# Two weight loads issued earlier in the mixer, and the last two chunks' weight and bias of the second norm moved to VectorE

## What was changed

The first two piece loads, with the wait in front of them, are issued at the top of step 8, ahead of the next weight load and of the stores of the finished block. In the drain, the weight and bias passes of the last two chunks are done by VectorE, right ahead of the reduction that reads them, and no longer by GpSimd.

```diff
             for it in range(N):
                 blk, j = it // PAIRS, it % PAIRS
+                s = it - FIRST
+                if s == 0:
+                    sp.wait_ge(S["lo_cut"], PAIRS * FILLS + 2 * KD)
+                    load_part(0)
+                    load_part(1)
                 if it >= PAIRS - 2 and it + 2 < N:
                     load_weights(it + 2)
...
                 if it + 1 < N:
                     spread_decay(it + 1)
-                s = it - FIRST
-                if s == 0:
-                    sp.wait_ge(S["lo_cut"], PAIRS * FILLS + 2 * KD)
-                    load_part(0)
-                    load_part(1)
                 if 0 <= s and s + 2 < PARTS:
                     load_part(s + 2)
...
+        def on_vector(age, cc):
+            return age is None and cc >= 3
...
-                if live(5, age, cc):
+                if live(5, age, cc) and not on_vector(age, cc):
                     hid = h1[:, (cc - 5) % 2, :]
                     pool.wait_ge(S["h_norm"], m - 5 + 1)
...
+                if whole and on_vector(age, cc):
+                    dve.wait_ge(S["h_norm"], m - 5 + 1)
+                    dve.tensor_tensor(hid, hid, g2[:, :], ALU.mult).then_inc(S["g2_mul"], 1)
+                    dve.wait_ge(S["g2_mul"], m - 5 + 1)
+                    dve.tensor_tensor(hid, hid, n2[:, :], ALU.add).then_inc(S["n2_add"], 1)
                 if whole:
                     dve.wait_ge(S["n2_add"], m - 5 + 1)
                     dve.tensor_reduce(mx[:, 1:2], hid, AX.X, ALU.max, apply_absolute_value=True).then_inc(S["qst"], 1)
```

## What the kernel has to compute

```python
x = _layernorm(x + mixer(rmsnorm(x)))           # 16 heads, chunks of 128 tokens
x = _layernorm(x + xattn(x, ctx))
h = layernorm(x, ln1_g, ln1_b)
h = bitlinear(h, w1, b1)                        # 512 -> 2048
h = gelu(h, approximate=False)
h = layernorm(h, ln2_g, ln2_b)                  # the second norm: (h - mu) * rstd * g + b
h = bitlinear(h, w2, b2)                        # 2048 -> 512
x = _layernorm(x + h)
```

## Where the time went without the edit

| | before |
|---|---|
| median of three runs | 2635.8 us |
| the profiled execution | 2634.43 us, span 2632.7 us |
| TensorE busy | 2504.6 us (95%) |
| VectorE busy | 2175.0 us (83%) |
| ScalarE busy | 1808.6 us (69%) |
| GpSimd busy | 1070.3 us (41%) |
| GpSimd, weight of the second norm (L1542) | 32 x 4548 ns |
| GpSimd, bias of the second norm (L1544) | 32 x 4546 ns |

### Its profile

How to read it: one execution, slowest core, us unless ns; L and a number is a source line. 1 busy time by engine, 2 the same in 40 slices (tenths; PEclk the granted TensorE clock), 3 DMA queues, 4 the chain that set the end, 5 groups by cost and what they waited for, 6 DMA issues and landing times. The chain is left out here.

```text
span 2632.7 us, 51215 instructions
## 1 busy us (share of the span) xinstructions
PE 2504.6 (95%) x18661; PEld 1594.6 (61%) x18722; DVE 2175.0 (83%) x4011; ACT 1808.6 (69%) x2864; POOL 1070.3 (41%) x1242
## 2 busy tenths in 40 slices
PE   7999999999999999999999999869999999999974
PEld 4555566566566566566566656557767677676742
DVE  7999688888889888888889978527888888888876
ACT  7887587587587687587678657415777677777753
POOL 1223233243332232333333323214766757666763
PEclk9999999999999999999999999989999999999997
DMA  6553343332343343253253243050000000000000
GB/s 189 182 180 108 137 148 132 121 142 99 123 142 116 130 148 129 92 178 131 100 184 145 82 142 114 21 220 13 22 21 22 22 21 22 25 18 25 13 13 16
DMA packets 98970, 255.84 MB, mean 97 GB/s; under 512 B 10400, under 2 KB 40224, under 8 KB 89376
## 3 DMA queue, kind: packets, MB, share of 16 engines
q1 hardware_dynamic: 98720, 252.54, 28.1%
HBM read 214.23 MB, written 38.27 MB: 96 GB/s over the span
## 5 line engine op out<-in xcount | busy, mean ns | idle before, releaser
L986 DVE SCALAR_TENSOR_TENSOR m_xbc<-m_raw,m_cw,m_xbc 128x512 f32<-128x512 f32 x960 | 810.6, 844 | 144.3 <-ACT m_xbc L755 122.9
L212 PE MATMUL m_pj<-m_xs,m_wp 128*128 128x512 f16 x1536 | 584.5, 381 | 5.2 <-ACT m_zb L765 4.0
L213 PE MATMUL m_pj<-m_xs,m_wp 128*128 128x512 f16 x1536 | 583.8, 380 | 0.0
L214 PE MATMUL m_pj<-m_xs,m_wp 128*128 128x512 f16 x1536 | 583.5, 380 | 0.0
L415 POOL COPY m_tails<-m_raw 128x3 f32<-128x3 f32 x320 | 92.1, 288 | 755.2 <-ACT m_xbc L755 754.9
L754 ACT ACTIVATE m_raw<-m_pj 128x512 f32<-128x512 f32 x320 | 188.8, 590 | 188.7 <-PE m_pj L214 188.3
L214 PEld LDWEIGHTS m_pj<-m_xs,m_wp 128*128 128x128 f16 x1536 | 150.7, 98 | 182.5 <-issue 2.2
L212 PEld LDWEIGHTS m_pj<-m_xs,m_wp 128*128 128x128 f16 x1536 | 153.8, 100 | 165.7 <-issue 9.2
L760 ACT ACTIVATE m_xbc<-m_xbc 128x512 f32<-128x512 f32 x320 | 201.0, 628 | 74.8 <-DVE m_xbc L986 73.7
L755 ACT ACTIVATE m_xbc<-m_pj,m_cb,m_cw 128x512 f32<-128x512 f32 x320 | 246.7, 771 | 0.0
L213 PEld LDWEIGHTS m_pj<-m_xs,m_wp 128*128 128x128 f16 x1536 | 150.6, 98 | 152.7 <-issue 1.4
(11 more groups left out here) (243 smaller groups left out, 5866.2 us busy)
## 6 DMA issues: line engine op xcount, KB each, us to landing
m_wp<-parts SPq DMA_DIRECT2D x56, 1536.0 KB, 8.5
m_cumB<-cums SPq DMA_DIRECT2D x64, 512.0 KB, 3.7
m_ecB<-ecums SPq DMA_DIRECT2D x128, 128.0 KB, 3.0
parts<-m_wp SPq DMA_DIRECT2D x8, 1536.0 KB, 7.9
m_xin<-in_x SPq DMA_DIRECT2D x8, 1024.0 KB, 11.1
m_xr<-in_x SPq DMA_DIRECT2D x8, 1024.0 KB, 7.2
x<-m_xr SPq DMA_DIRECT2D x32, 256.0 KB, 2.0
late<-in_w1T SPq DMA_DIRECT2D x16, 512.0 KB, 5.3
```

The lines of the kernel that those rows point to most:

```text
L212: eng.matmul(out, ahi(k), bhi(k), start=(k == 0), stop=False)
L213: eng.matmul(out, ahi(k), blo(k), start=False, stop=False)
L214: mm = eng.matmul(out, alo(k), bhi(k), start=False, stop=(k == n - 1))
L986: dve.scalar_tensor_tensor(out=acc, in0=raw[t % 2][:, k:k + T], scalar=cw[:, ch:ch + 1, k], in1=acc, op0=ALU.mult, op1=ALU.add).then_inc(S ...
```

## Measured

New time over old: 0.9947, so faster.

The kernel after takes 2620.46 us, the median of five runs (2619.3 to 2622.17), against 2634.59 us before (five runs, 2632.95 to 2636.12): 14.1 us less. The ratio is 0.9947, 95% interval 0.9932 to 0.9961, so the gain is half a per cent and clear of 1. The profiled execution took 2620.46 us, its span is 2618.7 us, 14.0 us under the span before.

The account below looks back on a forecast made before the run. The prediction took TensorE to bound the mixer up to its end, and the drain's chain of passes to be unhidden. Sum: 2635.8 - 5.7 (mixer) - 7.9 (drain) = 2622.2 us, range 2617.5 to 2628.

Parts of the forecast that it names:

- Its first term: Mixer, ninth step: loads issued ahead of the stores end TensorE's 4.0 us gap and 1.7 us of slow matmuls, 5.7 us.
- Its second: Drain: 2.3 us left of the earlier Gelu, 4.6 us from the faster pair, about 1 us from queueing; together 7.9 us.
- The last chunk's Gelu about 6 us earlier: Drain: without GpSimd's chunk 30 pair, Gelu about 6 us earlier; after VectorE's two 2.3 us passes about 2.3 us left.
- The last chunk's pair, 9.2 us on GpSimd against 4.6 on VectorE: Drain, last chunk: weight and bias passes take 9.2 us on GpSimd against 4.6 us on VectorE, so 4.6 us go.
- About 1 us for no longer queueing behind GpSimd's power: Drain, last chunk: its pair no longer queues behind GpSimd's power, about 1 us.
- The way to slower: Mixer's gain lost to a new wait, VectorE's four passes (9.2 us) all on the chain: 2645 us; chance of slower 0.02.

## Looking back

### Why the prediction held, and which of its terms did not

Main cause: the change shortens two unrelated stretches. In the mixer it takes ScalarE's wait for a weight piece away, which had starved TensorE: 5.85 us. The drain, from GpSimd's weight pass of chunk 29 to the end of the kernel, is 8.85 us shorter: 4.5 us because the last chunk's pair of passes is faster on VectorE, 2.9 us because TensorE's last matmuls run at the higher granted clock, 1.3 us because that pair starts earlier; 0.1 us is left over. By the medians the kernel is 14.1 us faster (2634.59 to 2620.46, ratio 0.9947, interval 0.9932 to 0.9961). The forecast of 2622.2 us, from 5.7 us in the mixer and 7.9 in the drain, was 1.7 us off. Its first term is shown in mechanism and size. Its second came out near by luck: 2 us too much for the earlier start, and nothing for the clock, which gave 2.9.

**The mixer, forecast 5.7 us, measured 5.85.** The step was that ScalarE idles 23.1 us for a weight piece whose load is issued behind three stores, and that TensorE loses 3.99 us of idle time and 1.7 us of slow matmuls to it. With the two loads alone moved, the kernel took 2628.55 us against 2635.88, and the stretch around that step went from 245.68 to 239.83 us. With only the first of the two loads moved the stretch was 239.83 us again. So the wait for the first piece is the cause, and not the bytes in the burst of transfers behind the stores: the second piece stayed in it, the DMA engines were 0.94 to 0.98 busy, and TensorE lost nothing. The gain lasts because TensorE is what the mixer waits for: as stage two begins the kernel is still 5.65 us ahead (4.67 us, with a start that was 0.98 us later). How the 5.85 us divide between the idle time and the slow matmuls was not tested apart.

**The drain, forecast 7.9 us, measured 8.85.** With the drain alone changed the kernel took 2626.51 us against 2635.88, and the last 74.27 us became 65.54. Term by term, from the traces of the kernels before and after:

- *The last chunk's Gelu about 6 us earlier, of which 2.3 us are left at its variance.* This step failed in size: counted from chunk 29's weight pass, the Gelu came 4.1 us earlier and 0.6 us were left. The sum as written does not come out either: 6 us less two passes of 2.3 us is 1.4. The forecast took away the hold on VectorE's two passes (4.53 and 4.72 us became 0.43 and 0.54) and overlooked what stood next behind it. The last chunk's first matmuls run at a granted clock of 0.50 until near their end in both kernels, after 12.0 us in which TensorE was idle before and 7.9 us after; VectorE now waits for them, 2.90, 0.89, 0.96 and 0.38 us, 5.1 us in all, where before it waited 1.02 us. With chunk 30's passes alone moved the gain was at the edge of what runs resolve: 2633.38 us against 2634.67, and 2.5 us in the trace.
- *The last chunk's pair, 9.2 us on GpSimd against 4.6 on VectorE.* Held: 9.18 us became 4.64. The Trainium skill's GPSIMD Engine Reference, section 3.1, gives 4497 ns against 2293 ns for an addition of two such operands of 2048 columns; this case's trace agrees, with 4.50 to 4.58 us on GpSimd and 2.28 to 2.29 us on VectorE. With the last chunk alone moved the kernel took 2629.75 us against 2635.88, and the last stretch fell by 5.5 of the 8.8 us.
- *About 1 us for no longer queueing behind GpSimd's power* (GpSimd raises the variance of chunk 30's output norm to a power, ahead of the last chunk's pair in its program). Near in size, 0.7 us (from the last chunk's variance to the start of its pair, 6.00 us became 5.28), but not for this reason. The pass on VectorE still stands behind that power, because VectorE's own output pass of chunk 30 comes first and waits 0.66 us for it. With the last chunk's pair alone moved, that way became 0.5 us longer, 6.53 us. What went was a wait that the forecast did not name: before, VectorE waited 1.57 us for chunk 30's second matmul ahead of that output norm. With chunk 30's pair alone moved this wait is gone, and the way is 1.25 us shorter, 4.75 us: VectorE's two passes put the variance off, and the matmul is over before VectorE needs it.
- *Not in the forecast: 2.9 us from the granted clock.* The last chunk's transposes and second matmul took 1.89 and 6.12 us at granted clocks of 0.50 and 0.60, after 7.12 us in which TensorE was idle; they take 1.07 and 3.63 us at 1.00, after 1.54 us of idle time, because the faster pair brings them close behind the chunk before. With 28 additional matmuls filling that idle time, and no pass moved, the same matmuls took 1.07 and 3.40 us (15 of 16 recorded), and the last stretch became 2.8 us shorter. That settles that the clock carries this part and not the passes themselves. The Trainium skill's page TensorE: Matmul & The Clock Gate says, in its part 1, that the array's default state is throttled to 1.2 GHz and that activity releases it to 2.4; the trace agrees with both levels, 0.50 and 1.00.

**The way to slower** that the forecast named, VectorE's four passes unhidden and the mixer's gain lost to a new wait, did not come about. Chunk 30's two passes did lie on the chain for 3.5 of their 4.6 us (the Gelu's 4.1 us shrank to 0.6), but the ended hold paid for them. The last chunk's two lie on it too, but GpSimd's slower pair had lain there before.

That GpSimd's pair is what holds VectorE up is shown: with chunk 30's pair alone moved, the two passes took 0.43 and 0.54 us. By what mechanism rests on the traces alone. In the whole trace before, VectorE's pass of 0.43 us and its output pass of 0.54 take 4.5 to 4.7 us in the three places where one of GpSimd's passes is already running as they start, and end 0.3 us behind it; the 61 others take 0.43 to 0.55. The Trainium skill's page SBUF — State Buffer, section Who interferes with whom, says that VectorE's `tensor_scalar` can take a port pair that it shares with GpSimd, that whoever issues first has it for the whole instruction, and that the other blocks fully; the rows fit that.

### What to carry to other kernels

A load that stands behind stores in one program-ordered queue inherits every wait of those stores; look for the engine that idles until such a load lands, and move only the first load that is needed. In a drain the passes are no longer hidden by other chunks: price each by its own row on the engine it could go to, and then look at what stands next behind the wait that you take away: here a hold of 8.3 us hid 5.1 us of waiting for slow matmuls. TensorE's last matmuls in a thin tail are to be priced at the granted clock of that stretch, and whatever shortens the idle time ahead of them may give back the clock as well, as it did here (2.9 us).

### What the runs showed that was not expected

- A blocked VectorE instruction is not shown as idle but as busy: 4.53 us for a pass of 0.43. In the drain before, VectorE's four output passes (L1898) averaged 2634 ns; those left alone took 0.55 us. A mean far above the same shape's shortest instruction is the sign.
- The granted clock in the last matmuls decided up to 2.9 us of the end: the same 16 matmuls of the last chunk took 3.63, 4.95, 5.36 and 6.12 us, after TensorE had been idle ahead of the transposes for 1.5, 3.1, 5.5 and 7.1 us.
- The stall that the early load removed was not of one size: with the load behind the stores the stretch around it took 243.63 to 246.30 us in five traces, and with the load ahead of them 239.83 us in all three. It looks as if the removed wait took its scatter with it, but eight traces do not show that.
